# Gated cross-attention and mixture-of-LoRA layer: scores computed transposed, with an element-wise running maximum

## The edit

The scores are computed transposed: a tile of 128 keys by the 512 columns of 4 heads and 128 tokens, two tiles to a step, so that a group has 7 steps (NPAIR). ScalarE copies each step's scores to SBUF. VectorE keeps an element-wise maximum over the tiles; at the end of the group it is transposed, reduced to one maximum for each token and head, and spread over all partitions. GpSimd subtracts it from the scores, ScalarE writes the exponential to PSUM and takes the high part, VectorE takes the low part and keeps an element-wise sum, whose column sums TensorE makes with a column of ones. The probabilities are never turned. The values are computed in the layout of keys by head size, for two groups at a time (256 columns), and not turned either. The output of a group is normalised before the projection, so that the projections of all groups accumulate in one bank. The banks of scores serve the exponentials later. The instructions of TensorE are issued in plain order.

The diff, without its unchanged context; the bodies of `max_transposes`, `max_spread`, `row_sums` and `inverse_spread` (4 transposes or 4 one-column matmuls each) and of the splits are left out:

```diff
+                part = sT[0:keys_in(2 * j), tile_slots(j), :]
+                n, t = part.shape[0], part.shape[1]
+                pool.tensor_tensor(part, part, mcol[0:n, :].unsqueeze(1).to_broadcast([n, t, QW]),
+                                   ALU.subtract).then_inc(sub_s, 1)
+            split(wo_raw, wo, wo_ld, wo_hi_s, wo_split, g, g)
 
...
+        def evict(g, j):
+            n, slots = keys_in(2 * j), tile_slots(j)
+            act.wait_ge(s_mm, NPAIR * g + j + 1)
+            act.activation(sT[0:n, slots, :], banks(s_bank(j), n, slots.stop - slots.start), ACT.Copy)\
+               .then_inc(s_ev, 1)
...
+        def exp(g, j):
+            n, slots = keys_in(2 * j), tile_slots(j)
+            act.wait_ge(sub_s, NPAIR * g + j + 1)
+            if j >= 2:
+                act.wait_ge(sm_s, SUM_STEPS * g + j - 1)
+            act.activation(banks(p_bank(j), n, slots.stop - slots.start), sT[0:n, slots, :], ACT.Exp)\
+               .then_inc(ex_s, 1)
...
+        def p_hi(g, j):
+            n, slots = keys_in(2 * j), tile_slots(j)
+            t = slots.stop - slots.start
+            act.wait_ge(ex_s, NPAIR * g + j + 1)
+            need(act, pv_mm, KT * g + (2 * (j - 1) if j >= 2 else 0))
+            act.activation(pT[j % 2][0][0:n, 0:t, :], banks(p_bank(j), n, t), ACT.Copy).then_inc(p_hi_s, 1)
...
+            more = g + 1 < KVH
+            for j in range(NPAIR):
+                evict(g, j)
+                if j == 1 and g >= 1:
+                    inverse_rows(g - 1)
+                if j == 2 and g >= 1:
+                    o_hi(g - 1)
+            if more:
+                q_copy(g + 1)
+                k_hi(g + 1, 0)
+            max_rows(g)
+            if more:
+                k_hi(g + 1, 1)
+                q_hi(g + 1)
+            exp(g, 0)
+            p_hi(g, 0)
+            if more:
+                k_hi(g + 1, 2)
+            exp(g, 1)
+            if more:
+                k_hi(g + 1, 3)
+            p_hi(g, 1)
+            for j in range(2, NPAIR):
+                exp(g, j)
+                p_hi(g, j)
+                if g % 2 == 0 and j in (2, 3, 4):
+                    v_hi(g // 2, j + 2)
+                elif g % 2 and more and j in (3, 5):
+                    v_hi(g // 2 + 1, (j - 3) // 2)
+            if g % 2 and more:
+                v_hi(g // 2 + 1, 2)
+                v_hi(g // 2 + 1, 3)
+        inverse_rows(KVH - 1)
+        o_hi(KVH - 1)
...
+        def running_max(g, j):
+
+            at = MAX_STEPS * g
+            if j == 1:
+                dve.wait_ge(s_ev, NPAIR * g + 2)
+                dve.tensor_tensor(rmax[:, :, :], banks(s_bank(1)), sT[:, 0:2, :], ALU.max).then_inc(mx_s, 1)
+            elif j < LAST - 1:
+                dve.wait_ge(s_ev, NPAIR * g + j + 1)
+                dve.wait_ge(mx_s, at + j - 1)
+                dve.tensor_tensor(rmax[:, :, :], banks(s_bank(j)), rmax[:, :, :], ALU.max).then_inc(mx_s, 1)
+            elif j == LAST - 1:
+                dve.wait_ge(s_ev, NPAIR * g + j + 1)
+                dve.wait_ge(mx_s, at + j - 1)
+                left, right = bank(s_bank(j)), bank(s_bank(j) + 1)
+                dve.tensor_tensor(right, right, rmax[:, 1, :], ALU.max).then_inc(mx_s, 1)
+                dve.tensor_tensor(rmax[:, 0, :], left, rmax[:, 0, :], ALU.max).then_inc(mx_s, 1)
+                dve.wait_ge(mx_s, at + j + 1)
+                dve.tensor_tensor(cmax[:, :], right, rmax[:, 0, :], ALU.max).then_inc(mx_s, 1)
+            else:
+                dve.wait_ge(s_ev, NPAIR * g + j + 1)
+                dve.wait_ge(mx_s, at + j + 1)
+                dve.tensor_tensor(cmax[0:TAIL, :], bank(s_bank(j))[0:TAIL, :], cmax[0:TAIL, :], ALU.max)\
+                   .then_inc(mx_s, 1)
+
...
+        def p_lo(g, j):
+            n, slots = keys_in(2 * j), tile_slots(j)
+            t = slots.stop - slots.start
+            dve.wait_ge(p_hi_s, NPAIR * g + j + 1)
+            dve.tensor_tensor(pT[j % 2][1][0:n, 0:t, :], banks(p_bank(j), n, t),
+                              f32(pT[j % 2][0][0:n, 0:t, :]), ALU.subtract).then_inc(p_lo_s, 1)
...
+        def running_sum(g, j):
+
+            at = SUM_STEPS * g
+            if j == 0:
+                dve.tensor_copy(psums[:, :, :], banks(p_bank(0))).then_inc(sm_s, 1)
+            elif j < LAST - 1:
+                dve.wait_ge(sm_s, at + j)
+                dve.tensor_tensor(psums[:, :, :], banks(p_bank(j)), psums[:, :, :], ALU.add).then_inc(sm_s, 1)
+            elif j == LAST - 1:
+                dve.wait_ge(p_lo_s, NPAIR * g + j + 1)
+                dve.wait_ge(sm_s, at + j)
+                left, right = bank(p_bank(j)), bank(p_bank(j) + 1)
+                dve.tensor_tensor(right, right, psums[:, 1, :], ALU.add).then_inc(sm_s, 1)
+                dve.tensor_tensor(psums[:, 0, :], left, psums[:, 0, :], ALU.add).then_inc(sm_s, 1)
+                dve.wait_ge(sm_s, at + j + 2)
+                dve.tensor_tensor(csum[:, :], right, psums[:, 0, :], ALU.add).then_inc(sm_s, 1)
+            else:
+                dve.wait_ge(sm_s, at + j + 2)
+                dve.tensor_tensor(csum[0:TAIL, :], bank(p_bank(j))[0:TAIL, :], csum[0:TAIL, :], ALU.add)\
+                   .then_inc(sm_s, 1)
...
+        def normalise(g):
+            dve.wait_ge(pv_mm, KT * (g + 1))
+            dve.wait_ge(rc_s, g + 1)
+            dve.tensor_tensor(bank(B_PV), bank(B_PV), rrow[:, :], ALU.mult).then_inc(on_s, 1)
...
+            more = g + 1 < KVH
+            if g >= 1:
+                row_inverse(g - 1)
+            else:
+                gated_residual()
+            running_max(g, 1)
+            if g >= 1:
+                normalise(g - 1)
+            running_max(g, 2)
+            if g >= 1:
+                o_lo(g - 1)
+            for j in range(3, NPAIR):
+                running_max(g, j)
+            row_max(g)
+            if more:
+                k_lo(g + 1, 0)
+                q_bias(g + 1)
+                k_lo(g + 1, 1)
+                q_lo(g + 1)
+            p_lo(g, 0)
+            if more:
+                k_lo(g + 1, 2)
+            running_sum(g, 0)
+            if more:
+                k_lo(g + 1, 3)
+            p_lo(g, 1)
+            running_sum(g, 1)
+            for j in range(2, NPAIR):
+                p_lo(g, j)
+                running_sum(g, j)
+                if g % 2 == 0 and j in (2, 3, 4):
+                    v_lo(g // 2, j + 2)
+                elif g % 2 and more and j in (3, 5):
+                    v_lo(g // 2 + 1, (j - 3) // 2)
+            if g % 2 and more:
+                v_lo(g // 2 + 1, 2)
+                v_lo(g // 2 + 1, 3)
+        dve.wait_ge(bb_ld, 16)
+        dve.tensor_scalar(tgbb[:, :], bb[:, :], tg[:, 1:2], None, ALU.mult).then_inc(f_bias, 1)
+        row_inverse(KVH - 1)
+        normalise(KVH - 1)
+        o_lo(KVH - 1)
+        dve.wait_ge(acc_0, 1)
+        dve.wait_ge(o_mm, KVH)
+        dve.scalar_tensor_tensor(acc[:, :], bank(B_ACC), tg[:, 0:1], acc[:, :], ALU.mult, ALU.add)\
+           .then_inc(x1_s, 1)
...
-        def prob_transposes(g, kt):
-            if kt == 0:
-                pe.wait_ge(ex_b, GQ * (g + 1))
-                pe.wait_ge(v_split, NVX * g + 2)
-            elif kt >= len(t_banks(g)):
-                pe.wait_ge(pt_lo, KT * g + kt - len(t_banks(g)) + 1)
-            elif g + 1 < KVH:
-                pe.wait_ge(vt_ev, NCH * (g + 1))
-            n = keys_in(kt)
-            yield from transposes([(t_bank(g, kt)[0:n, h * TOK:(h + 1) * TOK],
-                                    prob[h][:, kt * P:kt * P + n]) for h in range(GQ)], t_mm)
...
+        def value_tile(pair, kt):
...
+            last = kt in (2 * u + 1, KT - 1)
+            for k in range(DC):
+                product(bank(v_bank(u))[0:m, kt % 2 * 2 * HD:(kt % 2 + 1) * 2 * HD],
+                        [a[:, k, kt * P:kt * P + m] for a in ctx], [w[:, k, :] for w in wv],
+                        k == 0, k == DC - 1, v_mm if last and k == DC - 1 else None)
...
+        def scores(g, j):
+            if j == 0:
+                pe.wait_ge(q_split, g + 1)
+                pe.wait_ge(k_split, NCH * (g + 1))
+                need(pe, sm_s, SUM_STEPS * g - 1)
+            elif j == 1:
+                need(pe, sm_s, SUM_STEPS * g)
             else:
...
+                pe.wait_ge(s_ev, NPAIR * g + j - 1)
+                if j >= 3:
+                    pe.wait_ge(mx_s, MAX_STEPS * g + j - 2)
+            for i, kt in enumerate(tiles_of(j)):
+                m = keys_in(kt) + keys_in(kt) % 2
+                product(bank(s_bank(j) + i)[0:m, :], [a[:, kt * P:kt * P + m] for a in kh],
+                        [a[:, :, :].rearrange("p h t -> p (h t)") for a in qh], True, True,
+                        s_mm if kt == tiles_of(j)[-1] else None)
...
+        def values(g, j):
+            if j == 0:
+                pe.wait_ge(v_split, v_count(g // 2, VU_EARLY - 1))
+                pe.wait_ge(q_split, min(KVH, g + 2))
+            elif g % 2 == 0 and j >= VU_EARLY:
```

(175 more changed lines are left out.)

498 lines of the change are left out of this document (190 added, 308 removed).

## What the kernel has to compute

```python
# x: (4, 256, 512), ctx: (4, 1601, 512); 32 heads in 8 groups of 4, head size 128
def xattn(query, kv):                       # query = layernorm(x)
    q = (query @ Wq + bq).reshape(B, L, 8, 4, 128)
    k_, v_ = jnp.split(kv @ Wkv + bkv, 2, axis=-1)
    k, v = k_.reshape(B, 1601, 8, 128), v_.reshape(B, 1601, 8, 128)
    scores = jnp.einsum('blkgd,bmkd->bkglm', q, k) * scale
    attn = jax.nn.softmax(scores, axis=-1)
    o = jnp.einsum('bkglm,bmkd->blkgd', attn, v).reshape(B, L, 32 * 128)
    return o @ Wo + bo
x = x + jnp.tanh(g_xattn[0]) * xattn(layernorm(x), ctx)
x = x + jnp.tanh(g_ffn[0]) * ffn(layernorm(x))   # base layer + top-2 of 8 LoRA experts
```

## The kernel as it stood

| what | value |
| --- | --- |
| time, median of 3 runs | 448.61 us |
| span of the profiled execution, slowest core | 444.1 us |
| time of the runs, lowest to highest | 448.4 to 463.81 us |
| spans of the eight cores | 431.5 to 444.1 us |
| TensorE busy | 413.2 us (93%) |
| VectorE busy | 255.2 us (57%) |
| ScalarE busy | 197.0 us (44%) |
| GpSimd busy | 134.2 us (30%) |
| chain that ended last, TensorE's share | 87% |

### One profiled run, no edit

How to read it: one execution, slowest core, us unless ns; L and a number is a source line. 1 busy time by engine, 2 the same in 40 slices (tenths; PEclk the granted TensorE clock), 3 DMA queues, 4 the chain that set the end, 5 groups by cost and what they waited for, 6 DMA issues and landing times.

```text
span 444.1 us, 7200 instructions; the slowest of 8 cores (431.5 to 444.1 us)
## 1 busy us (share of the span) xinstructions
PE 413.2 (93%) x2235; PEld 361.1 (81%) x2235; DVE 255.2 (57%) x450; ACT 197.0 (44%) x372; POOL 134.2 (30%) x79
## 2 busy tenths in 40 slices
PE   2985798999999999999999999999999999999847
PEld 2775786898889988898889988898889888997633
DVE  2784237666556647565656646565746655566552
ACT  3643153345444544355444544454444544446400
POOL 2013924010761029200851049100941052001410
PEclk9999699999999999999999999999999999999977
DMA  7966030101500060102301060004200030002000
GB/s 178 290 164 238 0 120 1 25 1 21 193 1 24 2 214 0 26 0 84 131 1 24 2 213 1 24 1 132 84 25 0 2 120 1 1 0 97 0 0 24
DMA packets 8291, 27.36 MB, mean 62 GB/s; under 512 B 1216, under 2 KB 3264, under 8 KB 6080
## 3 DMA queue, kind: packets, MB, share of 16 engines
q1 hardware_dynamic: 8256, 26.92, 19.0%
HBM read 26.65 MB, written 0.26 MB: 61 GB/s over the span
## 4 chain that ended last, share of the span: by engine, by line
PE 87%; DMA 6%; DVE 2%; POOL 2%; issue 1%; ACT 1%; SPq 0%; DVEq 0%; POOLq 0%; ACTq 0%
PE psum L679 25%; PE psum L681 24%; PE psum L683 24%; PE psum L715 14%; DMA wq_raw<-in_Wq 4%; DMA ctx_raw<-in_ctxT 2%; PE psum L875 1%; POOL wq_lo L350 1%; PE psum L870 0%; DVE pT_lo L607 0%; POOL wq_hi L347 0%; DVE xn L640 0%; SPq L286 0%; PE psum L883 0%; DVE acc L571 0%
## 5 line engine op out<-in xcount | busy, mean ns | idle before, releaser
L715 PE MATMUL psum<-ident,prob 128*128 128x128 f32 (+1 forms) x416 | 106.5, 272 | 2.2 <-DVE pT_lo L607 2.1
L607 DVE TENSOR_TENSOR pT_lo<-psum,pT_hi 128x512 fp32r<-128x512 f32 (+1 forms) x104 | 71.3, 689 | 63.5 <-ACT pT_hi L463 63.2
L463 ACT ACTIVATE pT_hi<-psum 128x512 fp32r<-128x512 f32 (+1 forms) x104 | 62.1, 598 | 96.1 <-PE psum L715 95.1
L581 DVE TENSOR_REDUCE mx<-psum 128x1 f32<-128x402 f32 (+1 forms) x128 | 69.2, 571 | 30.3 <-PE psum L683 29.9
L347 POOL TENSOR_SCALAR wo_hi<-wo_raw 128x2048 fp32r<-128x2048 f32 x8 | 15.3, 1918 | 185.0 <-DMA wo_raw<-in_Wo 185.0
L439 ACT ACTIVATE prob<-psum,nmax 128x1206 f32<-128x1206 f32 x32 | 40.6, 1269 | 65.1 <-DVE nmax L585 65.1
L715 PEld LDWEIGHTS psum<-ident,prob 128*128 128x128 f32 (+1 forms) x416 | 57.2, 140 | 7.3 <-issue 5.4
L679 PE MATMUL psum<-ctx_hi,wk_lo 128*128 128x402 f32 (+1 forms) x128 | 53.4, 417 | 8.9 <-DVE ctx_lo L493 8.9
L679 PE MATMUL psum<-pT_hi,v_lo 128*128 128x512 f32 (+1 forms) x104 | 48.6, 468 | 0.7 <-DVE pT_lo L607 0.7
L681 PE MATMUL psum<-ctx_lo,wk_hi 128*128 128x402 f32 (+1 forms) x128 | 48.5, 379 | 0.0
L681 PE MATMUL psum<-pT_lo,v_hi 128*128 128x512 f32 (+1 forms) x104 | 47.4, 456 | 0.0
(11 more groups left out here) (115 smaller groups left out, 749.8 us busy)
## 6 DMA issues: line engine op xcount, KB each, us to landing
wq_raw<-in_Wq SPq DMA_DIRECT2D x8, 1024.0 KB, 5.6
wo_raw<-in_Wo SPq DMA_DIRECT2D x8, 1024.0 KB, 5.0
wk_raw<-in_Wk SPq DMA_DIRECT2D x8, 256.0 KB, 2.7
wv_raw<-in_Wv SPq DMA_DIRECT2D x8, 256.0 KB, 5.2
ctx_raw<-in_ctxT SPq DMA_DIRECT2D x4, 402.0 KB, 9.9
WbT<-in_WbT SPq DMA_DIRECT2D x1, 1024.0 KB, 11.6
ctx_raw<-in_ctxT SPq DMA_DIRECT2D x4, 201.0 KB, 5.4
ctx_raw<-in_ctxT SPq DMA_DIRECT2D x2, 395.0 KB, 13.0
```

What stands on the lines that cost most here:

```text
L463: act.activation(pT[i % PT_SLOTS][0][0:n, :], t_bank(g, i)[0:n, :], ACT.Copy)\
L581: dve.tensor_reduce(part[:, c:c + 1], bank(c, CHUNKS[c][2]), AX.X, ALU.max)\
L607: dve.tensor_tensor(pT[i % PT_SLOTS][1][0:n, :], t_bank(g, i)[0:n, :], f32(pT[i % PT_SLOTS][0][0:n, :]), ALU.subtract).then_inc(pt_lo, 1)
L715: ins = nc.tensor.transpose(o, source, ident[:, :])
```

## Expected

It took the other engines' long chains to bound the changed kernel: stages of about 16, 11 and 21 us made 48 to 49 us a group, no shorter than before, plus about 8 us in the last group; 453 us, range 424 to 480.

## Timing with the edit

The kernel now needs 10.7% more time.

The changed kernel takes 494.43 us (median of 4 runs, 494.08 to 495.94). Against the kernel before on the same chip that is a ratio of 1.1075, 95% interval 1.1008 to 1.1143: slower by about 11%.

A forecast was written before the change was run, and what follows sets the result against it.

The forecast's parts named there:

- TensorE bounds the kernel before: Kernel before, mid-run: TensorE is busy throughout and issues 276 matmuls per group, about 49 us.
- TensorE's work down to about 44.5 us a group: 65 transposes per group removed, 12 added: TensorE's work falls to about 44.5 us, saving 36 us if nothing else bound.
- The stage of the scores: Score, copy and maximum through two buffers, with the projections that wait for the normalised output: about 16 us a group.
- From the last score to the first product: Last maximum, transposes, reduction, spread, subtraction, exponential, high part: some 11 us, mostly covered by the next keys and queries.
- The seven steps of products: VectorE has about 3 us in each, because a buffer comes free only after its sum: 21 us a group.
- The last group: No other work covers its chain; its inverse, normalising and projection add about 8 us.

The follow-up runs named there:

- second profile: The changed kernel measured again without edits, on one chip with the kernel whose value copies come one step later: 500.82 us, ratio 1.1248.

## Looking back

### Why the prediction was wrong

The main cause of the loss is that TensorE, the busiest engine, is no longer fed: its idle time rose from 30.9 to 97.1 us, while its own work fell by only 28.8 us at full clock, and 11.2 us more went to a lowered clock. That one of these waits costs time was shown by moving a single product of the probabilities with the values ahead of the value tile in front of it: 481.85 in place of 494.43 us (and of 493.62 us for the kernel without GpSimd's subtractions, on the same chip), with 84.9 us of idle time. With the copies of the values out of PSUM put one step later as well, the kernel took 481.58 us: the idle time was down to 73.3 us on its slowest core, but the loss to the clock was up from 17.2 to 36.6 us. That the amount of new work in GpSimd's subtractions or in VectorE's sums is not the cause was shown too: without GpSimd's subtractions the kernel took 493.62 us, and without four of the seven sums on VectorE 498.88 us, with TensorE's waits nearly as they were. No run gave the new layout the interleaved order of the kernel before, so how much of the idle time comes from the plain order and how much from the layout is open.

The forecast was 453 us, 424 to 480; measured were 494.43 us.

- TensorE bounds the kernel before, 49 us a group: right, the six middle groups took 49.0 to 49.2 us with no gap.
- The change takes TensorE's work down to about 44.5 us a group and some 36 us in all: the mechanism was right. The groups after have 45.2 and 48.9 us of busy time, of which 1.6 to 1.7 us are clock, so 45.4 us on average at full clock, and 28.8 us less over the span. The tiles of 256 columns cost half of those of 512 (0.12 and 0.23 us from start to start), so their narrower form is no loss.
- The stage of the scores takes about 16 us: 15.5 measured.
- From the last score to the first product some 11 us, mostly covered by the next keys and queries: **this step failed**. The stage takes 16.9 us up to the first value tile, and the first product starts 2.6 us later still. The forecast summed the links of the chain and took the work of TensorE beside it for free cover; but queries, keys and transposes keep TensorE busy for 13.2 us, longer than the chain as forecast, and at their end the first value tile waits another 2.9 us for banks that the keys' low part still holds, with the first product behind it in the order. The chain itself was too short in the sum as well: its operands are complete 14.4 us after the last score. A stage of two parallel strands is here as long as the longer one plus the wait where they meet.
- The seven steps of products take 21 us, set by VectorE: the size was about right, 22.0 us, the reason was not, so that was luck. With eight value tiles TensorE itself fills all 22.0 us. With five, it waits 3.7 us, most of it because an exponential on ScalarE stands behind a copy of values: with these copies one step later the waits for low parts of the probabilities fell from 26.2 to 15.6 us over the run, while leaving out four sums on VectorE left them as they were.
- The clock was in no term of the sum. In six of seven groups the 2.9 us wait is followed by about 3.3 us at half clock, which costs 1.6 to 1.7 us each; with the wait filled by matmuls that nobody needs, the half clock behind it was gone. That kernel took 488.96 us, which is nearer to 494.43 us than the changed kernel's own two measurements are to each other (6.4 us).
- The last group has nothing to cover its chain and was forecast longer by about 8 us: it is longer by 10.6 us. From its last score to its first product 13.8 us pass, of which TensorE works 2.2; here the chain is seen bare, and it is longer than the 11 us of the forecast.
- The start was not in the sum: the first score comes 15 us later, the first group gives 7.5 us of it back.

Three stages of 16, 11 and 21 us made the 48 to 49 us of the forecast; 15.5, 16.9 and 22.0 us make the 54.4 us of the trace. Over six groups, 54.3 us on average, that is some 35 us of the 41 us by which the forecast fell short, and the start is most of the rest.

The waits for the running maximum (0.8 us), for the column maximum (0.8 us) and for the normalised output (1.0 us) in each group, and the bare chain of the last one, are read from the trace; no run took them away.

### What to carry to other kernels

Work taken from the busiest engine is a gain only while something independent remains to fill its waits. As the two programs read, the transposes that were removed had been filler between the matmuls, and the maximum over all tiles that replaced the one per head made the exponentials of a whole group wait for its last score; no run tried either by itself. Add up such a stage strand by strand, TensorE's own work beside the chain, and look at every place where an in-order queue holds a ready instruction behind one that waits. Put the instruction that ends the chain first, and the filler that shares a bank with something else behind it.

### What the hardware showed that was not expected

- A granted clock of 0.81, mostly for about 15 us on end, in stages in which TensorE had been busy without a gap (two groups of the kernel whose first product was moved ahead, three groups of the changed kernel in its second profile, all groups but the last of the one with later value copies). In the first profile of the change there was none, though TensorE was busy there in the same stages, and in the profile of the kernel before, which kept TensorE busy from 90 to 390 us, the clock stayed at 1.00 throughout. The Trainium skill describes in "TensorE: Matmul & The Clock Gate", section "Seeing it yourself", a current limit that takes a whole die to 13/16 of the clock. 13/16 is 0.81, so the level agrees with these stretches. That the kernel before held 1.00 for 300 us with TensorE busier shows that a busy TensorE alone need not bring it on. What brings the level on in one execution and not in another was not tried.
- The same subtraction of 128 by 512 on VectorE for the low part of the queries took 2.13 us before, on average, with both operands in SBUF, and 0.69 us after, with one of them in PSUM. The place of the operands alone does not do it: of the eight in the kernel before, the one that met no GpSimd work took 0.68 us, and the other seven, 1.86 to 3.95 us long, all began while GpSimd was at a subtraction with both operands in SBUF and ended 0.54 to 0.56 us after it. These rows read as if VectorE stood still until GpSimd's subtraction had ended; no run changed either.
